# Seven GpSimd tiles a step, and every sum over the dims in VectorE reductions

### What does this kernel compute?

```python
e = jnp.stack([tbl_f[ids[:, f]] for f in range(32)], axis=1)        # 2048, 32, 16
x0, xk, outs = e, e, []
for W in (W0, W1, W2):                                              # (32, 32, 64), then (32, 64, 64) twice
    xk = jax.nn.relu(jnp.einsum('bmd,bhd,mhk->bkd', x0, xk, W))     # 2048, 64, 16
    outs.append(jnp.sum(xk, axis=2))
h = jnp.concatenate([jnp.concatenate(outs, axis=1), dense_ctx], axis=1)   # 2048, 208
h = jnp.maximum(h @ W_top1 + b_top1, 0.0)                           # 512
h = jnp.maximum(h @ W_top2 + b_top2, 0.0)                           # 256
return h @ W_top3
```

### What was edited?

GpSimd makes seven tiles in each step (two in both units of layer 1 and in the first of layer 2, one in the last), where it made five or six, and VectorE makes the others. The order of the 512 columns of a half of the dims goes from (dim, row) to (row, dim) within each run, and the partitions of `x0t` from (16 rows, field) to (pair of runs, field, run). VectorE's `tensor_reduce` now sums all three layers over eight dims, once a step and layer; GpSimd's `add_halves` is gone, and for layers 0 and 1 one `fold` matmul per block is left on TensorE where there were four for each. Writes of `x0_rows` go in eight transfers of 32 KB a step and not four of 64 KB. GpSimd makes 5 gathers and not 8 ahead of the first unit beside the 48 of the first three steps, and some work of the start is reordered.

```diff
-FIRST_STEPS, EARLY, PER_UNIT = 3, 8, 4
+FIRST_STEPS, EARLY, PER_UNIT = 3, 5, 4
...
-    if layer == 0 or (layer, s) == (1, 0) or (layer, s, g) == (1, 1, 0):
+    if layer == 0 or (layer, s) == (1, 0):
         return []
-    if g == 1 or (layer == 2 and s % 4 == 3):
+    if (layer, g) == (2, 1):
         return [(ROT - 1, 1)]
     return [(ROT - 2, 2)]
...
-PIECES[2:4] = [(UNITS[2], 0, 3), PIECES[3], (UNITS[2], 3, 4)]
+PIECES[2:4] = [(UNITS[2], 0, 2), PIECES[3], (UNITS[2], 2, 4)]
...
-    return sum((layer, n, g) not in UNITS[:SELECTED] for n in range(s + 1))
+    return sum((layer, n, g) not in UNITS[:SELECTED] or bool(pool_ops(layer, n, g)) for n in range(s + 1))
...
-        xsum = [sb(f"x{n + 1}_sum", [P, STEPS_PER_BLOCK * ROWS_HI, RUN // 2]) for n in range(2)]
-        x3_sum = sb("x3_sum", [P, 2, STEPS_PER_BLOCK, STEP_B])
+        x_sum = [sb(f"x{n + 1}_sum", [P, 2, STEPS_PER_BLOCK, STEP_B]) for n in range(3)]
...
-
-        zp = sb("zp", [P, 3, STEP])
+        zp = sb("zp", [P, POOL_RING, 2, STEP])
...
-            return 64 * (s // X0TS + 1)
+            return 128 * (s // X0TS + 1)
...
-                for dh in dim_halves:
+                for pair in range(PAIRS):
+                    rows = slice(pair * P // PAIRS, (pair + 1) * P // PAIRS)
                     for dup in range(DUP // FIELDS):
-                        sp.dma_start(x0_rows(s, dup * FIELDS, dh * BANK, [[RUN, ROWS_HI], [STEP, FIELDS], [1, RUN]]),
-                                     x0t[s % X0TS][:, dh, :]).then_inc(scratch_written[s % X0TS], 16)
+                        for dh in dim_halves:
+                            sp.dma_start(x0_rows(s, dup * FIELDS, dh * BANK + pair * 2 * RUN, [[STEP, FIELDS], [1, 2 * RUN]]),
+                                          x0t[s % X0TS][rows, dh, :]).then_inc(scratch_written[s % X0TS], 16)
...
+                if s == 1:
+                    write_scratch(s, [0])
...
-                nc.gpsimd.tensor_tensor(out=zp[:, 2 * g:2 * g + tiles, :],
+                nc.gpsimd.tensor_tensor(out=zp[:, n % POOL_RING, 0:tiles, :],
                                         in0=rot[s % SETS][:, first:first + tiles, :],
                                         in1=bass.AP(x_rep[layer - 1], g * STEP,
                                                     [[HALVES * STEP, P], [0, tiles], [1, STEP]]),
...
-
-            def add_halves(layer, c):
-                pool.wait_ge(evacuated, GROUP[layer, 2 * c + 1] + 1)
-                if c > 0:
-                    pool.wait_ge(top_written, TURN["fold01", c - 1] + 1)
-                pattern = [[STEPS_PER_BLOCK * BANK, P], [RUN, STEPS_PER_BLOCK * ROWS_HI], [1, RUN // 2]]
-                nc.gpsimd.tensor_tensor(out=xsum[layer][:, :, :], in0=bass.AP(xs[layer], 0, pattern),
-                                        in1=bass.AP(xs[layer], RUN // 2, pattern), op=ALU.add
-                                        ).then_inc(summed[layer], 1)
...
                     n += 1
-                if (layer, s, g) == (1, 1, 1):
-                    add_halves(0, 0)
-                if (layer, g) == (2, 1) and s % 2 == 1 and s + 1 < STEPS:
-                    add_halves(0, (s + 1) // 2)
-                if (layer, g) == (2, 0) and s % 2 == 0:
-                    add_halves(1, s // 2)
...
 
-            def sum_dims(s):
+            def sum_dims(layer, s):
 
                 c = s // STEPS_PER_BLOCK
-                dve.wait_ge(evacuated, GROUP[2, s] + 1)
+                dve.wait_ge(evacuated, GROUP[layer, s] + 1)
                 if c > 1:
-                    dve.wait_ge(top_written, TURN["fold2", c // 2 - 1] + 1)
-                nc.vector.tensor_reduce(out=x3_sum[:, c % 2, s % STEPS_PER_BLOCK, :],
-                                        in_=xs[2][:, s % 2, :].rearrange("p (b d) -> p b d", d=DLOW),
-                                        axis=mybir.AxisListType.X, op=ALU.add).then_inc(summed[2], 1)
-
-            for n in range(ROWS_HI):
-                nc.vector.memset(own[n * FIELDS:(n + 1) * FIELDS, n % 2:n % 2 + 1], 1.0)
-                ins = nc.vector.memset(own[n * FIELDS:(n + 1) * FIELDS, 1 - n % 2:2 - n % 2], 0.0)
-            ins.then_inc(own_ready, 1)
+                    dve.wait_ge(top_written, TURN["fold2", c // 2 - 1] + 1 if layer == 2 else TURN["fold01", c - 2] + 1)
+                nc.vector.tensor_reduce(out=x_sum[layer][:, c % 2, s % STEPS_PER_BLOCK, :],
+                                        in_=xs[layer][:, s % 2, :].rearrange("p (b d) -> p b d", d=DLOW),
+                                        axis=mybir.AxisListType.X, op=ALU.add).then_inc(summed[layer], 1)
+
+
+            dve.wait_ge(base_in, 16)
+            dve.wait_ge(idx_in, 16)
...
             for (layer, s, g), first, end in PIECES:
-
+                if layer == 1 and g == 1 and first == 0:
+                    sum_dims(0, s)
+                if (layer, s) == (0, 2):
+                    sum_dims(1, 0)
+                if (layer, g) == (2, 1) and s + 1 < STEPS:
+                    sum_dims(1, s + 1)
                 if layer == 0 and s >= 3:
-                    sum_dims(s - 3)
+                    sum_dims(2, s - 3)
                 if (layer, s, g) == (2, STEPS - 2, 0):
-                    sum_dims(STEPS - 3)
+                    sum_dims(2, STEPS - 3)
                 if (layer, s, g) == (2, STEPS - 1, 1):
-                    sum_dims(STEPS - 2)
+                    sum_dims(2, STEPS - 2)
                 for i in range(first, end):
                     product(layer, s, g, i)
 
 
-            sum_dims(STEPS - 1)
+            sum_dims(2, STEPS - 1)
             for t in range(1, TOP1 // P, 2):
                 dve.wait_ge(last_h1, t + 1)
...
-                nc.scalar.activation(x0t[s % X0TS][:, :, :].rearrange("p h (d b) -> p h d b", d=DLOW),
-                                     emb[s % EMBS][:, :, :].rearrange("p b (h d) -> p h d b", h=DHIGH), ACT.Copy
+                nc.scalar.activation(x0t[s % X0TS][:, :, :].rearrange("p h (b d) -> p h b d", d=DLOW),
+                                     emb[s % EMBS][:, :, :].rearrange("p b (h d) -> p h b d", h=DHIGH), ACT.Copy
                                      ).then_inc(x0t_ready, 1)
...
                 if s >= 2:
-                    act.wait_ge(summed[layer], s - 1 if layer == 2 else s // 2)
-                if layer == 2:
-                    bank, = banks(layer, s)
-                    nc.scalar.activation(xs[2][:, s % 2, :].rearrange("p (q b d) -> p q d b", q=ROWS_HI, d=DLOW),
-                                         acc[bank][:, :].rearrange("p (q d b) -> p q d b", q=ROWS_HI, d=DLOW),
-                                         ACT.Relu).then_inc(evacuated, 1)
-                    return
+                    act.wait_ge(summed[layer], s - 1)
...
-                    ins = contract((layer, s), wk[layer - 1][:, ROT * g + first + j, :], zp[:, 2 * g + j, :],
+                    ins = contract((layer, s), wk[layer - 1][:, ROT * g + first + j, :], zp[:, n % POOL_RING, j, :],
                                    False, False)
                 ins.then_inc(zp_used, 1)
 
-            def block_columns(layer, c, d):
-
-                return xsum[layer][:, :, d * ROWS_LO:(d + 1) * ROWS_LO]
+            def fold_halves(out, layer, c):
+
+                return nc.tensor.matmul(out, fold[:, :], x_sum[layer][:, c % 2, :, :], start=True, stop=True)
 
             def top_fold01(c):
 
+                pe.wait_ge(top_read, TURN["fold01", c])
                 for layer in range(2):
-                    pe.wait_ge(summed[layer], c + 1)
-                pe.wait_ge(top_read, TURN["fold01", c])
-                for d in range(DLOW // 2):
-                    for layer in range(2):
-                        ins = nc.tensor.matmul(top_ps[HID * layer:HID * layer + HID, 0, :], fold[:, :],
-                                               block_columns(layer, c, d), start=d == 0, stop=d == DLOW // 2 - 1)
+                    pe.wait_ge(summed[layer], STEPS_PER_BLOCK * (c + 1))
+                    ins = fold_halves(top_ps[HID * layer:HID * layer + HID, 0, :], layer, c)
                 ins.then_inc(top_written, 1)
...
-    by_step = plain("ids").reshape(STEPS, ROWS_HI, ROWS_LO, FIELDS)
-    arrays["ids"] = np.ascontiguousarray(by_step.transpose(1, 3, 0, 2).reshape(P, STEPS * GATHERS))
+    by_step = plain("ids").reshape(STEPS, PAIRS, 2, ROWS_LO, FIELDS)
+    arrays["ids"] = np.ascontiguousarray(by_step.transpose(1, 4, 2, 0, 3).reshape(P, STEPS * GATHERS))
```

More of the change, by code:

```diff
@@ L461, in product @@
                                         ).then_inc(zv_ready, 1)
-            def sum_dims(s):
+            def sum_dims(layer, s):
                 c = s // STEPS_PER_BLOCK
-                dve.wait_ge(evacuated, GROUP[2, s] + 1)
+                dve.wait_ge(evacuated, GROUP[layer, s] + 1)
                 if c > 1:
-                    dve.wait_ge(top_written, TURN["fold2", c // 2 - 1] + 1)
-                nc.vector.tensor_reduce(out=x3_sum[:, c % 2, s % STEPS_PER_BLOCK, :],
```

(68 more changed lines are left out.)

### What did one profiled run look like?

How to read it: one execution, slowest core, us unless ns; L and a number is a source line. 1 busy time by engine, 2 the same in 40 slices (tenths; PEclk the granted TensorE clock), 3 DMA queues, 4 the chain that set the end, 5 groups by cost and what they waited for, 6 DMA issues and landing times.

```text
span 1164.4 us, 17272 instructions
## 1 busy us (share of the span) xinstructions
PE 1114.4 (96%) x6796; PEld 496.6 (43%) x6796; DVE 1096.6 (94%) x573; ACT 322.5 (28%) x523; POOL 944.4 (81%) x676
## 2 busy tenths in 40 slices
PE   1798999999999999999999999999999999999998
PEld 1223333334444444444444444444444444444556
DVE  0688999999999999999999999999999999999985
ACT  1012222233232222323222332323233232323222
POOL 7778788888888888888888888888888888885530
PEclk9998999999999999999999999999999999999999
DMA  4657666675567676566767656667755676775330
GB/s 107 231 161 232 212 244 223 232 237 160 178 219 237 214 248 197 177 197 222 228 226 238 197 162 225 217 226 229 242 182 169 214 229 219 240 224 175 132 73 1
DMA packets 113696, 232.10 MB, mean 199 GB/s; under 512 B 18720, under 2 KB 44464, under 8 KB 113616
## 3 DMA queue, kind: packets, MB, share of 16 engines
q1 hardware_dynamic: 60408, 160.83, 39.5%
q10 hardware_dynamic: 36824, 65.95, 19.8%
q0 software_dynamic: 16384, 4.23, 2.9%
HBM read 157.00 MB, written 8.40 MB: 142 GB/s over the span
## 4 chain that ended last, share of the span: by engine, by line
PE 85%; DVE 6%; DMA 4%; issue 2%; POOL 1%; SPq 1%; ACT 0%; ACTq 0%; DVEq 0%
PE acc L689 77%; DVE zv L458 6%; DMA rot<-x_rows 2%; PE top_ps L817 2%; PE acc L738 1%; POOL emb L386 1%; PE top_ps L762 1%; PE top_ps L804 1%; PE top_ps L807 1%; DMA x_rows<-x0t 1%; SPq L332 1%; PE top_ps L825 0%; DMA x_rep<-x_sb 0%; SPq L313 0%; DMA emb<-tables,idx 0%
## 5 line engine op out<-in xcount | busy, mean ns | idle before, releaser
L458 DVE TENSOR_TENSOR zv<-x_ps,rot 128x2048 f32<-128x2048 f32 (+1 forms) x524 | 1076.5, 2124 | 38.9 <-DMA rot<-x_rows 25.9
L689 PE MATMUL acc<-zv,w_sb 128*64 128x512 f32 x3380 | 768.1, 593 | 8.1 <-DVE zv L458 7.4
L386 POOL DMA_INDIRECT emb<-tables,idx x512 | 487.7, 953 | 140.8 <-issue 136.0
L689 PEld LDWEIGHTS acc<-zv,w_sb 128*64 128x64 f32 x3380 | 275.2, 137 | 411.6 <-issue 335.0
L400 POOL TENSOR_TENSOR zp<-rot,x_rep 128x1024 f32<-128x1024 f32 x125 | 416.3, 3331 | 39.8 <-DMA x_rep<-x_sb 23.4
L524 ACT ACTIVATE x_ps<-x_rep 128x1024 f32<-128x1024 f32 x125 | 128.1, 1025 | 253.7 <-DVE zv L458 141.9
L689 PE MATMUL acc<-zp,w_sb 128*64 128x512 f32 x716 | 177.6, 592 | 0.0
L689 PE MATMUL acc<-zv,w 128*64 128x256 f32 x1024 | 122.8, 392 | 11.1 <-DVE zv L458 10.9
L689 PEld LDWEIGHTS acc<-zp,w_sb 128*64 128x64 f32 x716 | 56.4, 137 | 97.3 <-issue 90.2
L689 PEld LDWEIGHTS acc<-zv,w 128*64 128x64 f32 x1024 | 71.5, 140 | 60.6 <-DVE zv L458 22.8
L577 ACT ACTIVATE x_sb<-acc 128x256 f32<-128x256 f32 (+1 forms) x96 | 40.2, 453 | 192.5 <-PE acc L689 192.5
(11 more groups left out here) (55 smaller groups left out, 189.3 us busy)
## 6 DMA issues: line engine op xcount, KB each, us to landing
rot<-x_rows SPq DMA_DIRECT2D x256, 512.0 KB, 10.9
x_rep<-x_sb ACTq DMA_DIRECT2D x250, 256.0 KB
quad<-x_rows SPq DMA_DIRECT2D x30, 512.0 KB, 3.7
emb<-tables,idx POOLq DMA_INDIRECT x512
x_rows<-x0t SPq DMA_DIRECT2D x122, 64.0 KB
w_sb<-w SPq DMA_DIRECT2D x2, 512.0 KB, 4.7
wt<-w_top SPq DMA_DIRECT2D x1, 512.0 KB, 6.6
x_rows<-x0t ACTq DMA_DIRECT2D x6, 64.0 KB
```

The lines of the kernel that those rows point to most:

```text
L386: nc.gpsimd.indirect_dma_start(emb[s % EMBS][:, i, :], None, tables, bass.IndirectOffsetOnAxis(ap=idx[:, s, i:i + 1], axis=0)).then_inc(ga ...
L458: nc.vector.tensor_tensor(out=zv[:, n % RING, 0:tiles, :], in0=bass.AP(x_ps[slot(unit)], 0, [[STEP, P], [0, tiles], [1, STEP]]), in1=rot[s ...
L689: ins = nc.tensor.matmul(acc[bank][HID * ab:HID * ab + HID, 0:width], weights, z[:, ab * BANK + n * width:ab * BANK + (n + 1) * width], st ...
```

### How fast was the old version?

| | |
|---|---|
| median of 3 runs | 1168.28 us (1167.37 to 1169.27) |
| the profiled execution | 1166.73 us, its span 1164.4 us |
| TensorE (PE) busy | 1114.4 us, 96% |
| VectorE (DVE) busy | 1096.6 us, 94% |
| GpSimd (POOL) busy | 944.4 us, 81%, with 136.0 us more of "issue" ahead of its gathers |
| ScalarE (ACT) busy | 322.5 us, 28% |
| window 600 to 1000 us | PE 400.00, DVE 397.99, POOL 348.77 us busy, DMA share 0.66 |
| the chain that ended last | PE 85%, DVE 6%, DMA 4% |

### What happened to the run time?

The edit cost 2.9% of the run time.

The changed kernel takes 1202.13 us (median of 4 runs, 1201.69 to 1202.56) where the kernel before took 1167.82 us beside it: a ratio of 1.0293, 95% interval 1.028 to 1.0306. It is 34.3 us slower.

A forecast was written before the change was run, and what follows sets the result against it. The prediction took GpSimd's in-order work, 35.7 us a step, as the bound: its one-tile product ends at 1102 us, plus 98.8 us gives a span of 1201, and measured time lies 2 to 4 us above; forecast 1203 us, range 1191 to 1212.

The forecast's parts named there:

- GpSimd slowest by 1.5 us a step: GpSimd's in-order products and gathers: three units of 9.47 us plus one of 7.28 us make 35.7 us a step, against 34.2 us before.
- the rival in which they shrink as VectorE idles: GpSimd's products, stretched by VectorE's traffic, shrink enough to stay within 34 us a step; about 1163 us; faster had chance 0.05.
- The sum, 1203 us: GpSimd's work from first product near 71.9 us to a one-tile product ending at 1102, plus 98.8 us to the span's end.
- VectorE's trade: On VectorE each step, 1.25 single tiles of 1.21 us go and two reductions of 0.67 us come: a 0.17 us wash.
- The period itself: In the kernel before, GpSimd's work of 32.95 us plus one sum of 1.29 us, 34.2 us a step, equals the period.
- a microsecond or two: At the end of the run, lighter folding on TensorE may make the finish quicker by this much.
- 1163 us if GpSimd kept up: If GpSimd stays within 34 us a step, only VectorE's 0.17 us a step and a quicker start remain; faster had chance 0.05.

### Why was the prediction right, and which steps of it were not?

**The main cause.** The change makes GpSimd the slowest engine. It works in order, a product and then four gathers, and a step costs it three units of 9.47 us (two tiles and four gathers) and one of 7.28 us (one tile and four gathers), 35.7 us; two consecutive steps' first products lie 35.72 us apart in the trace after, while the other engines need 33.75 us, the pace with four of the sixteen gathers of a step left out. With one of sixteen gathers left out of the changed kernel it takes 1167.75 us, and with four left out 1149.97 us, against 1202.13 us: all of the loss of 34 us, and 18 us more, hangs on GpSimd's time. That the gathers come too late is ruled out: with eight and not five of them ahead of the first product the last one starts 5.6 us earlier, and the kernel took 1205.08 us. Their transfers are small, 4.23 of 232.64 MB, and leaving the same four out of the kernel before gave nothing (1166.96 beside 1167.08 us). With only GpSimd's larger share put into the kernel before it took 1239.39 us, as the half sums of 1.24 us a step stay on the engine as well.

**GpSimd slowest by 1.5 us a step, with its time taken from the spacing of its products.** This held: the measured pace over 28 steps is 35.55 us beside 34.06 us before (it is a little under 35.7 us because the first steps run on GpSimd's lead). The lengths of its instructions did not move with the load of VectorE, 4577 ns before and 4570 ns after for two tiles, so the rival in which they shrink as VectorE idles failed. The Trainium skill, SBUF — State Buffer, section Who interferes with whom, says that a VectorE instruction with at most one SBUF input outside the 2-port modes does not contend with GpSimd; VectorE's product reads one input from PSUM and one from SBUF, and the trace agrees.

**The sum, 1203 us for a measured 1202.13 us.** It added GpSimd's work from the start of its first product to the end of the one-tile product behind the last gather, then the time from TensorE's release of that tile to the end, as the kernel before had it. That it came so close is in part luck. The rows of these events in the kernel after, the start of GpSimd's next product (and so the end of that one-tile product), and TensorE's use of the tile:

```profile
1099.61 9.10 POOL L401 TENSOR_TENSOR zp<-rot,x_rep 128x2048 f32<-128x2048 f32 x2
```

```profile
1102.39 1.03 PE L678 MATMUL acc<-zp,w_sb 128*64 128x512 f32 x4
```

The one-tile product was put at 1102 us and ended at 1099.6 us, because the first product started at 70.35 and not 71.9 us and because the 115th unit has three gathers and not four. It was then taken to be used at once, but TensorE finished with it at 1103.4 us. From there to the end it was 97.2 and not 98.8 us. The errors of +2.4, -3.8 and +1.6 us cancel. In the kernel before with GpSimd's larger share alone, the tile of this unit was released 8.1 us after it was ready, so this step can be 8 us off when no gathers stand between the last two products.

**VectorE's trade, 1.25 single tiles for two reductions, a wash of 0.17 us a step.** Right. In an undisturbed step VectorE needs 33.68 us in the changed kernel, and before it was 33.62 us in three steps of four and 34.76 us in the fourth, 33.9 us on average: 0.2 us less. But the two halves of the trade are large, and VectorE is close behind GpSimd. With GpSimd's share put back and the reductions kept, VectorE was busy for 800 of 800 us and the kernel took 1187.08 us: giving GpSimd its old share back undoes only 15 of the 34 us.

**"The period itself": GpSimd full as an engine that binds.** This step failed. The prediction took GpSimd's 34.2 us of work a step, with no idle time, for what sets the step of the kernel before. With four of sixteen gathers left out of the kernel before, 5 us of its 34.2 us a step, the time was 1166.96 us beside 1167.08 us: nothing. It was matched to the others and held none of them. It even needed 0.1 us a step more than the pace of 34.06 us, and lived on its lead. Of its two tiles that are made from 1048.31 to 1052.88 us, TensorE's use in the kernel before begins at:

```profile
1057.32 1.89 PE L689 MATMUL acc<-zp,w_sb 128*64 128x512 f32 x8
```

That is 4.4 us of lead, late in the run. So its relief was worth nothing there, and 1.5 us a step more uses such a lead up in some three steps (an estimate, 4.4 / 1.5).

**The rest of the change worth "a microsecond or two", and 1163 us if GpSimd kept up.** This term was mis-sized. With the same four gathers left out of both, the changed kernel takes 1149.97 us and the kernel before 1166.96 us, so the rest is worth 17.0 us. The spans of the two profiled executions differ by 16.3 us: by the starts of the sums of layer 2, 6.3 us of it come before step 0's sum, 8.9 us from 28 steps that are 0.32 us shorter each, and 1.1 us at the end. 0.2 us of the 0.32 is VectorE's by the spacing of its sums. The other 0.1 us fits TensorE's folding, one matmul for four, since one step in four took 34.48 us and none of the later ones now takes over 34.03 us, but no run separated it. Nor was the quicker start taken apart, and its size varies: step 0's sum starts at 118.8 us with the four gathers left out, at 120.9 us in the changed kernel itself and at 125.2 us in the kernel before. The fewer early gathers are not its cause, since with eight of them it starts at 120.6 us. In the changed kernel only the start and the end of this gain are seen, the pace being GpSimd's.

### What carries over to other kernels?

For an engine that works in order, add up what one period costs from start to start of its instructions, gaps included, before it is given more work: here 81% busy over the whole span was an engine without a pause, as the 0.30 us between gathers belong to its work. An engine with no idle time is not for that the one that binds; take work off it alone and see, as here, where it binds after the change (52 us) and not before (0 us). When three engines are matched, a transfer of work must be costed on all three, and where that engine sets the pace, serial work ahead of its first product (here 0.9 us for each early gather) adds to the end nearly one for one.

### What did the runs show of the hardware?

- The length shown for a VectorE instruction in a full queue was more than what it cost here. A reduction shown as 0.67 us added 0.60 us to the step (34.81 - 33.62 = 1.19 us for two, with GpSimd's old share in the changed kernel), and a single tile shown as 1.21 us added 1.14 us (34.76 - 33.62, in the kernel before). The Trainium skill, Perfetto Trace Analysis, section Optimizing Scalar/DVE Operations, says that the write-acknowledgement half of an instruction's overhead overlaps with the next instruction; the 0.07 us here agree in direction.
- GpSimd needs 4.57 us for a product of 2048 float32 per partition where VectorE needs 2.28 us, and no load on VectorE, from 357 to 400 busy us in 400, moved it by more than 0.01 us. The Trainium skill, GPSIMD Engine Reference, section Elementwise — side-by-side cycle accounting, has 4497 and 2293 ns for a tensor_tensor add of this size; the traces, with a multiply, agree within 2%.
